# Eight of the 18 weight-sum units ahead of attention, and both lists respaced

**Profiler page.** One profiled execution on the slowest core, in us unless ns is written; L12 is line 12 of the kernel. 1 busy time (PEld: TensorE's weight loads), 2 busy tenths in 40 slices (PEclk: granted clock), 3 DMA queues, 4 the chain that ended last, 5 costly groups with the idle time before them and its releaser, 6 DMA issues.

```text
span 1441.6 us, 26214 instructions; the slowest of 8 cores (1432.6 to 1441.6 us)
## 1 busy us (share of the span) xinstructions
PE 1423.2 (99%) x10610; PEld 970.4 (67%) x10610; DVE 691.3 (48%) x989; ACT 334.9 (23%) x435; POOL 196.5 (14%) x248
## 2 busy tenths in 40 slices
PE   8999999999999999999999999999999999999998
PEld 5454444455666767888746888746888745888843
DVE  6652243344434342666513666613575612665613
ACT  5762111221112111232201232301232201232201
POOL 2895000012211111000002000002000002000002
PEclk9998999999999999999999999999999999999999
DMA  6757786368877887744669544669544569544444
GB/s 189 206 188 172 208 201 171 110 157 218 194 178 159 213 203 264 269 154 147 209 219 290 171 149 149 192 218 294 187 147 151 177 228 290 193 148 152 156 131 146
DMA packets 115993, 273.82 MB, mean 190 GB/s; under 512 B 42593, under 2 KB 53089, under 8 KB 112546
## 3 DMA queue, kind: packets, MB, share of 16 engines
q1 hardware_dynamic: 90626, 186.15, 41.3%
q0 software_dynamic: 17280, 76.56, 20.0%
q10 hardware_dynamic: 7968, 9.44, 2.2%
HBM read 218.24 MB, written 64.49 MB: 196 GB/s over the span
## 4 chain that ended last, share of the span: by engine, by line
PE 92%; DMA 3%; DVE 2%; issue 1%; ACT 1%; POOL 0%; SPq 0%; ACTq 0%; DVEq 0%; POOLq 0%
PE ps L237 91%; DMA pT_lo<-p_lo 1%; DMA wst_scr<-tb 1%; PE ps L360 1%; DMA wvf<-wqkvT 1%; DMA sx<-x 0%; DMA ring<-wst_scr 0%; DVE st L323 0%; DVE xnT_lo L228 0%; DVE tb L228 0%; DVE st L324 0%; ACT xnsc L349 0%; POOL wst_scr L89 0%; DVE d_s L228 0%; ACT s_sp L223 0%
## 5 line engine op out<-in xcount | busy, mean ns | idle before, releaser
L237 PE MATMUL ps<-xs,ring 128*128 128x256 f16 x5376 | 587.5, 273 | 0.9 <-DMA ring<-wst_scr 0.9
L237 PEld LDWEIGHTS ps<-xs,ring 128*128 128x128 f16 x5376 | 526.0, 98 | 62.8 <-issue 1.4
L237 PE MATMUL ps<-ring,hA_lo 128*128 128x512 f16 x672 | 254.7, 379 | 0.0
L237 PE MATMUL ps<-ring,hA_hi 128*128 128x512 f16 x672 | 254.7, 379 | 0.0
L237 PEld LDWEIGHTS ps<-ring,hA_lo 128*128 128x128 f16 x672 | 65.8, 98 | 78.9
L237 PEld LDWEIGHTS ps<-ring,hA_hi 128*128 128x128 f16 x672 | 65.7, 98 | 78.8
L237 PE MATMUL ps<-xnT_lo,wqh 128*128 128x512 f16 x256 | 98.3, 384 | 0.0
L237 PE MATMUL ps<-xnT_hi,wql 128*128 128x512 f16 x256 | 98.2, 384 | 0.0
L237 PE MATMUL ps<-xnT_hi,wqh 128*128 128x512 f16 x256 | 98.2, 384 | 0.0
L228 DVE TENSOR_TENSOR hA_lo<-fh,hA_hi 128x1536 f16<-128x1536 f32 (+1 forms) x48 | 95.2, 2018 | 1.7 <-ACT hA_hi L223 1.7
L237 PE MATMUL ps<-pT_hi,v_hi 128*128 128x128 f16 x544 | 91.9, 219 | 3.1 <-DMA pT_lo<-p_lo 3.1
(11 more groups left out here) (122 smaller groups left out, 1624.9 us busy)
## 6 DMA issues: line engine op xcount, KB each, us to landing
ring<-wst_scr SPq DMA_DIRECT2D x252, 512.0 KB, 3.5
pb<-wprep POOLq DMA_DIRECT2D x18, 1024.0 KB, 10.5
xs<-xs_scr POOLq DMA_DIRECT2D x7, 1792.0 KB, 16.3
wst_scr<-tb POOLq DMA_DIRECT2D x44, 256.0 KB, 9.4
wst_scr<-pb POOLq DMA_DIRECT2D x33, 256.0 KB, 8.7
xs_scr<-s_sp SPq DMA_DIRECT2D x16, 512.0 KB, 6.4
sscr<-stl SPq DMA_DIRECT2D x16, 512.0 KB, 3.4
sx<-sscr POOLq DMA_DIRECT2D x32, 256.0 KB, 5.8
```

Source lines behind the costliest of these rows:

```text
L237: return k.op("te", lambda e: e.matmul(out, lhsT, rhs, start=start, stop=stop, skip_group_check=shared), inc=inc)
```

**Timings so far.**

| what | value |
|---|---|
| time, median of 3 | 1441.21 us (1440.19 to 1444.25) |
| profiled execution, its own time | 1443.17 us |
| its span, slowest core | 1441.6 us (cores 1432.6 to 1441.6) |
| TensorE matmul busy | 1423.2 us, 99% |
| VectorE busy | 691.3 us, 48% |
| ScalarE busy | 334.9 us, 23% |
| GpSimd busy | 196.5 us, 14% |
| chain that ended last | PE 92%, DMA 3%, DVE 2% |

**Reference program.**

```
xn = layernorm(x)                              # per core x is [2048, 1024] f32
q, k, v = split(xn @ w_qkv.T, 3)               # 512 columns each
attn = softmax(causal(q @ k.T) / sqrt(512))
s = (attn @ v) @ w_out.T + b_out
h = silu(xn @ (w_gate/127).T) * (xn @ (w_up/127).T)   # hidden 3072, integer weights
g = silu(h @ (w_down/127).T)
out = x + s * g
```

**Modification.** One more unit is done in the q and k stage, so ten are left for attention. Both lists of places are respaced: in the q and k stage a unit follows every third group from group 2 to group 23, and in attention a unit follows blocks 1, 3, 5, 7 and 9 to 14. Blocks 4 and 6 lose theirs and block 5 gains one. The buffers and queues of a unit follow from `NEARLY` as before.

```diff
     NUNIT = 3 * NCELL
-    NEARLY = 7
-    early_at = {2: 0, 6: 1, 10: 2, 13: 3, 16: 4, 20: 5, 23: 6}
+    NEARLY = 8
+    early_at = {2: 0, 5: 1, 8: 2, 11: 3, 14: 4, 17: 5, 20: 6, 23: 7}
...
-    unit_at = {1, 3, 4, 6, 7, 9, 10, 11, 12, 13, 14}
+    unit_at = {1, 3, 5, 7, 9, 10, 11, 12, 13, 14}
```

**After the run.** About level: a run takes 0.25% less time than it did.

The kernel with the change takes 1438.66 us (median of 12 runs, lowest 1436.98), the kernel before 1444.3 us over its own 12 (lowest 1440.19). The ratio is 0.9975 with a 95% interval of 0.9966 to 0.9985, which is 3.6 us of 1444, with an interval of 2.2 to 4.9 us. The ratio leaves out three slow runs before and one after (1530 to 1598 us); without them the medians are 1443.0 and 1438.6 us.

The account below looks back on a forecast made before the run. The prediction took TensorE to bound the kernel where the change acts. It summed 1441.2 us minus 2.0 with 0.5 returned to about 1439.7 us, and predicted 1439.8 us, range 1436.5 to 1443.5.

Parts of the forecast that it names:

- TensorE bounds the kernel and only its waits can be won: Where the change acts, TensorE is the limit, busy all 100.00 us from 130 to 230 us; 3.1 us of waits winnable.
- the wait for the transposes goes, since its unit moves from block 4 to block 5: In attention, most of TensorE's 2.7 us wait for transposed probabilities goes, hidden by a longer block; 2.0 us taken off.
- a small new wait of 0.5 us comes back: A little waiting returns elsewhere, entered in the sum as 0.5 us for a new small wait.
- TensorE's wait for the weight ring: TensorE's 0.9 us wait for the ring was expected to stay.
- there is no clock to win back: The granted clock is 1.00 throughout the windows read, so no gain was entered for it.
- the forecast change within 0.3%: Whole kernel time changes by no more than 0.3% either way, chance 0.84.
- denser early units could stall TensorE in the q and k stage: In the q and k stage, delayed weight loads and VectorE evictions stall TensorE, about 1447 us; slower by over 0.3%: 0.06.
- Order on VectorE or traffic: In attention, unit sums run just ahead of the row maximum; transposes then take 10.26 us beside that unit's stores.

**Why the direction was right and the gain came out more than twice the forecast.**

**The main cause.** One unit of weight sums, placed behind the fourth attention block, sent seven stores of 256 KB just before the DMA transposes of block 6. The longest landing of a transpose was then 8.0 to 11.0 us on the eight cores, where the median is 4.2 to 4.4 us, and TensorE waited for transposes for 2.2 us in the mean of the cores, 3.2 us at most. Behind the stall the granted clock fell to half on four of the eight cores, which cost each of them another 1.7 us. The change moves that unit one block on, the wait falls to 0.1 us, and the kernel gets faster by a factor of 0.9975 (0.9966 to 0.9985). With that one unit moved and nothing else changed, the slowest of cores 0 to 3 (the four that kept their clock on the chip of these runs) went from 1441.4 to 1436.4 us; with eight early units and ten in attention, but one of them left behind block 4, it was 1440.7 us. With the unit left in its place and only its stores held back until the transposes had landed, it was 1433.9 and 1434.1 us.

**That TensorE bounds the kernel and only its waits can be won: right.** It is busy 99% of the span before and after.

**That the wait for the transposes goes, since its unit moves from block 4 to block 5: right, and this is the step that carried the forecast.** Its size was nearly right too: 2.0 us were taken off in the sum, and 2.1 us went in the mean of the cores. The prediction gave as the reason that the next block is longer and hides more. That is half shown: the longest landing fell as well, from 8.0 to 11.0 us before to 6.9 to 8.5 us after, and no run tells what each part is worth.

**That a small new wait of 0.5 us comes back: not seen in attention.** In the changed kernel no block there waited for its transposes for longer than 0.4 us. TensorE's wait for the weight ring, forecast to stay, was 0.5 us in the mean of the cores before and 0.8 us after, in one profiled execution of each.

**That there is no clock to win back: wrong, and this is the term that made most of what the forecast fell short by.** It was read from windows of 100 us on core 5, where the clock stood at 1.00. That core, of all those with a wait of 2 us or more, was the only one without a dip behind it. On cores 1, 2, 3 and 7 the clock fell to the 1.2 GHz level behind a wait of 2.0 to 3.2 us, and lost 1.7 us each time. On cores 0, 4 and 6, whose waits were 1.3 us or less, it did not. The Trainium skill, page "TensorE: Matmul & The Clock Gate", section "Part 1: The HAM clock gate (the "warmup" mystery)", says that a gate ahead of the array gives 1.2 or 2.4 GHz by how busy TensorE has recently been. Behind this wait the traces agree, with 0.50 and 1.00 as the two levels; the 0.81 that core 5 showed ahead of attention, with TensorE never idle, is neither. The sum should have been 2.1 us of waiting and 0.9 us of clock (1.7 us on four of eight cores), 3.0 us, where 1.5 us was forecast. Of the 1.5 us between them the clock makes 0.9 us and the small wait that was put back and did not come 0.5 us. What is measured, 3.6 us, holds the 3.0 us within its interval of 2.2 to 4.9 us.

**The time itself.** The range of 1436.5 to 1443.5 us held the 1438.66 us. The gain forecast, 1441.2 to 1439.8 us, was about 0.1%, and 0.25% was measured, so the forecast change within 0.3% came true near its edge. That the time came within 1.1 us of 1439.8 us is in part luck. The kernel before, 1441.21 us by the three runs known beforehand, came out at 1443.0 us over the nine runs that the ratio goes by, so the start of the sum was 1.8 us too low and its gain 2.1 us too small, and the two errors nearly cancel.

**That denser early units could stall TensorE in the q and k stage: this did not happen.** The cost went to VectorE, which waited for the stores of the unit before for 3.2 us there before and for 31.4 us after. From 130 to 230 us TensorE was busy for 100.00 of 100 us in both. The last two lists are VectorE's longest waits from 130 to 290 us, first of the kernel after on its slowest core, then of the kernel before on its own:

```profile
DVE wqh L296 <- DMA wqf<-wqkvT: 34.9, 3, 12.6
DVE tb L228 <- DMA wst_scr<-tb: 31.4, 4, 9.1
```

```profile
DVE wqh L296 <- DMA wqf<-wqkvT: 42.7, 5, 11.6
...
DVE tb L228 <- DMA wst_scr<-tb: 3.2, 1, 3.2
```

**Order on VectorE or traffic: traffic.** The prediction named both, the sums ahead of the row maximum and the stores beside the transposes. Leaving the sums out did not shorten the wait (2.7 us in the mean, against 2.2 us), though on core 1 transposes and stores were both issued 2.8 us earlier. Holding the stores back until the transposes had landed took the wait to 0.1 us with the sums in place, and the longest landing from 10.4 to 6.4 us on core 1. The Trainium skill, page "DMA: Bandwidth & Descriptors", section "Queues, rings and completion order", says that each DMA engine goes round-robin between its queues. What the traces show is that transposes on SyncE's queue, issued behind stores on GpSimd's queue, land late; no run here shows the order of the packets.

**What stays open.** Other waits of TensorE move from one execution to the next: in the feed-forward network the slowest core of the kernel after waited 4.9 us in two waits, each with a dip behind it, and the slowest core of the kernel before had none. These are reached through the loads of `sx`, which the change does not touch, and they were not tested. In one profiled execution of each, waits and dips in the feed-forward network together cost 1.3 us more after than before in the mean of the cores, and the clock lost from 64 to 132 us, ahead of attention, was 1.7 us less. So the accounting of 3.0 us covers attention and not the whole kernel. In the kernel before, units also stood behind blocks 3 and 4 in a row; moving the one behind block 3 instead was not tried.

**What to carry to other kernels.**

When bulk transfers and a small transfer that TensorE waits for meet, place the bulk behind the small one, or beside a longer block of matmuls; issuing the small one 2.8 us earlier, with the bulk still right ahead of it, bought nothing here. Here a stall of 2.0 to 3.6 us in attention cost the stall and, in 8 of 12 cases, 1.7 us or more of lost clock behind it; price such a stall with both. Read waits and clock on all cores and in windows of a few microseconds: 100 us windows on one core hid 0.9 of the 3.0 us that attention gave back. And ask why the slowest core is the slowest before reading the gain from it: here it was a clock loss elsewhere.

**What was not expected of the hardware.**

A single stall of 2.0 to 3.6 us in an otherwise full TensorE was followed by some microseconds with a granted clock down to 0.50 in most cases (1.7 us of work lost, once 3.4 us), but not in all: in the kernel before, four of five such cores showed it, while 2.7 us on core 5 left the clock at 1.00. With a unit left behind block 4 and eight early ones, waits of 3.6 and 2.7 us had the dip and one of 2.2 us had none (cores 0 to 3); with the sums left out, waits of 3.5 and 2.1 us had it and waits of 3.0 and 3.4 us had none. Behind the waits for transposes below 2 us (1.3 us and less) none of these cores showed one. So the length of a stall alone does not decide it, and what else does was not found.
